# Attention weighed in one product of 128 columns in every third unit, with one column summed on GpSimd

## What was changed

In units with `lo == 0` and `kt % 3 == 0` the product with the low values is gone: one product takes 128 columns of `va` (64 high, the one, 63 low) and writes all 128 rows of `ps_y`. The low value of the last column is left over. GpSimd multiplies `ph` by it, per key, and adds this over the units of the round into `acc`, at last into `tail`; one product with `to_last` at the end of the round sums `tail` over the keys into row 63 of `ps_y`. `ph` gets a fourth buffer. After the round 128 rows are copied and turned back, and `finish` adds the low rows to the high ones: a copy, an addition and a multiplication where there was a multiplication. `diagonals` is placed among the new GpSimd work, and the block of zeros shrinks to one row per partition, repeated in the transfer.

```diff
--- before.py
+++ after.py
@@ -911,6 +911,7 @@
     MAXIMA_AHEAD = 9
     BLANKED_AT = range(8, 24)
     PREFETCHED_AT = 26
+    ONE_PASS_OF = 3
     BLANK = E * N // len(BLANKED_AT)
     PIECES_KV = ((0, 1), (1, 2), (2, 4), (4, 8))
     ROUNDS = [(0, c, b) for c in range(NC) for b in range(2)] + [(1, c, b) for c in reversed(range(NC)) for b in range(2)]
@@ -938,6 +939,12 @@
     assert plan[-1].stop == T
     closes = {begin[n + 1] - 1: n for n in range(R)}

+    one_pass = [lo == 0 and kt % ONE_PASS_OF == 0 for _, kt, lo in second]
+    passes_to = [sum(one_pass[:t + 1]) for t in range(T)]
+    adds_to = [sum(one_pass[s] and s not in begin for s in range(t + 1)) for t in range(T)]
+    diagonals_at = {max(0, begin[n] - MAXIMA_AHEAD + 1) if n != 2 else begin[n] - SPREAD_AHEAD - 1: n for n in range(2, R)}
+    assert len(diagonals_at) == R - 2
+
     with ExitStack() as ctx:
         m = Pool(nc, ctx)
         identb = m.sb("sa_identb", [P, P], BF16)
@@ -946,7 +953,7 @@
         late_q = m.sb("sa_late_q", [P, P], BF16)
         onesf = m.sb("sa_onesf", [P, P])
         ones = m.sb("sa_ones", [P, DA], F32R)
-        zeros = m.sb("sa_zeros", [P, BLANK // P * RW])
+        zeros = m.sb("sa_zeros", [P, RW])
         ks = [m.sb(f"sa_ks{g}", [P, N], F32R) for g in range(KV)]
         kb = [m.sb(f"sa_kb{g}", [DA, N], F32R) for g in range(KV)]
         va = [m.sb(f"sa_va{g}", [P, NT, VW], F32R) for g in range(KV)]
@@ -955,9 +962,14 @@
         mx = [m.sb(f"sa_mx{b}", [P, TPC, NC]) for b in range(2)]
         m4 = [m.sb(f"sa_m4{b}", [P, TPC]) for b in range(2)]
         dg = [m.sb(f"sa_dg{b}", [P, TPC, P], F32R) for b in range(2)]
-        ph = [m.sb(f"sa_ph{b}", [P, CH], F32R) for b in range(3)]
+        ph = [m.sb(f"sa_ph{b}", [P, CH], F32R) for b in range(4)]
         pl = [m.sb(f"sa_pl{b}", [P, CH], F32R) for b in range(3)]
-        ysb = m.sb("sa_ysb", [DA, CH])
+        acc = m.sb("sa_acc", [P, CH])
+        part = [m.sb(f"sa_part{b}", [P, CH]) for b in range(2)]
+        tail = [m.sb(f"sa_tail{b}", [P, CH], F32R) for b in range(2)]
+        to_last = m.sb("sa_to_last", [P, DA], F32R)
+        total = m.sb("sa_total", [P, TPC, D])
+        ysb = m.sb("sa_ysb", [P, CH])
         rec = m.sb("sa_rec", [P, TPC])
         yo = [m.sb(f"sa_yo{b}", [P, TPC, D]) for b in range(2)]
         ps_n = [m.bank(f"sa_ps_n{b}") for b in range(2)]
@@ -983,8 +995,12 @@
         ph_done = m.sem("sa_ph_done")
         pl_done = m.sem("sa_pl_done")
         p_used = m.sem("sa_p_used")
+        scaled = m.sem("sa_scaled")
+        added = m.sem("sa_added")
+        last_set = m.sem("sa_last_set")
         y_kept = m.sem("sa_y_kept")
         y_turned = m.sem("sa_y_turned")
+        total_done = m.sem("sa_total_done")
         rec_done = m.sem("sa_rec_done")
         y_done = m.sem("sa_y_done")
         stored = [m.sem(f"sa_stored{b}") for b in range(2)]
@@ -1033,7 +1049,7 @@
                     if n == BLANKED_AT.start:
                         sp.wait_ge(zeros_set, 1)
                     at = (n - BLANKED_AT.start) * BLANK
-                    sp.dma_start(io["sorted_rows"][at:at + BLANK, :].rearrange("(p r) f -> p (r f)", p=P), zeros[:]).then_inc(blanked, 16)
+                    sp.dma_start(io["sorted_rows"][at:at + BLANK, :].rearrange("(p r) f -> p r f", p=P), spread(zeros[:], 1, BLANK // P)).then_inc(blanked, 16)
                 if n == PREFETCHED_AT:
                     for tile, name in ((keep.ident, "ident"), (keep.wr, "w_r"), (keep.wo, "w_o"), (keep.ln2, "ln2"), (keep.plan, "plan")):
                         src = io[name].rearrange("(k p) o -> p k o", p=P) if name in ("w_r", "w_o") else io[name]
@@ -1061,16 +1077,38 @@
                 for it in range(TPC):
                     pool.tensor_scalar(dg[n % 2][:, it, :], ident[:], m4[n % 2][:, it:it + 1], -1.0, ALU.mult, ALU.mult).then_inc(diag_done, 1)

+            def add_last(t):
+
+                n, kt, _ = second[t]
+                low = va[ROUNDS[n][0]][:, kt, 2 * DA - 2:2 * DA - 1].bitcast(F32)
+                weights, i = ph[t % 4][:].bitcast(F32), passes_to[t] - 1
+                is_first, is_last = t == begin[n], not any(one_pass[t + 1:begin[n + 1]])
+                to = tail[n % 2] if is_last else acc
+                if is_first and n >= 2:
+                    pool.wait_ge(p_used, begin[n - 1])
+                if i > 0:
+                    pool.wait_ge(scaled, i)
+                    pool.wait_ge(added, adds_to[t - 1])
+                pool.wait_ge(ph_done, t + 1)
+                pool.tensor_scalar(to[:] if is_first else part[i % 2][:], weights, low, 1.0, ALU.mult, ALU.mult).then_inc(scaled, 1)
+                if not is_first:
+                    pool.wait_ge(scaled, i + 1)
+                    pool.tensor_tensor(to[:], part[i % 2][:], acc[:], ALU.add).then_inc(added, 1)
+
             for n in range(2):
                 diagonals(n)
-            for n in range(2, R):
-                diagonals(n)
+            for t in range(T):
+                if one_pass[t]:
+                    add_last(t)
+                if t in diagonals_at:
+                    diagonals(diagonals_at[t])

         @block.tensor
         def _(pe):
             pe.wait_ge(const_in, 16)
             pe.wait_ge(cast_in, 48)
             pe.wait_ge(ones_set, 3)
+            pe.wait_ge(last_set, 2)

             def first_pass(f):
                 n, it, kc, cols = first[f]
@@ -1115,23 +1153,30 @@
                 if t == begin[n] and n > 0:
                     pe.wait_ge(y_kept, n)
                 pe.wait_ge(ph_done, t + 1)
+                if one_pass[t]:
+                    pe.matmul(ps_y[:, lo:CH], va[g][:, kt, 0:P], ph[t % 4][:, lo:CH], start=t == begin[n], stop=False, skip_group_check=True)
+                    return
                 out = ps_y[0:DA, lo:CH]
-                pe.matmul(out, va[g][:, kt, 0:DA], ph[t % 3][:, lo:CH], start=t == begin[n], stop=False)
-                pe.matmul(out, va[g][:, kt, DA:2 * DA], ph[t % 3][:, lo:CH], start=False, stop=False)
+                pe.matmul(out, va[g][:, kt, 0:DA], ph[t % 4][:, lo:CH], start=False, stop=False, skip_group_check=True)
+                pe.matmul(out, va[g][:, kt, DA:2 * DA], ph[t % 4][:, lo:CH], start=False, stop=False, skip_group_check=True)

             def weigh_low(t):
                 n, kt, lo = second[t]
                 g = ROUNDS[n][0]
+                if t + 1 == begin[n + 1]:
+                    pe.wait_ge(scaled, passes_to[t])
+                    pe.wait_ge(added, adds_to[t])
+                    pe.matmul(ps_y[0:DA, :], to_last[:], tail[n % 2][:], start=False, stop=False, skip_group_check=True)
                 pe.wait_ge(pl_done, t + 1)
                 pe.matmul(ps_y[0:DA, lo:CH], va[g][:, kt, 0:DA], pl[t % 3][:, lo:CH], start=False,
-                          stop=t + 1 == begin[n + 1]).then_inc(p_used, 1)
+                          stop=t + 1 == begin[n + 1], skip_group_check=True).then_inc(p_used, 1)

             def turn_back(n):
                 pe.wait_ge(y_kept, n + 1)
                 if n > 0:
                     pe.wait_ge(y_done, n)
                 for it in range(TPC):
-                    last = pe.transpose(ps_x[:, it * DA:(it + 1) * DA], ysb[:, it * P:(it + 1) * P], ident[0:DA, 0:DA])
+                    last = pe.transpose(ps_x[:, it * P:(it + 1) * P], ysb[:, it * P:(it + 1) * P], ident[:])
                 last.then_inc(y_turned, 1)

             for n in range(2):
@@ -1178,7 +1223,7 @@
                 act.wait_ge(p_used, begin[n + 1])
                 if n > 0:
                     act.wait_ge(y_turned, n)
-                act.activation(ysb[:], ps_y[0:DA, :], ACT.Copy).then_inc(y_kept, 1)
+                act.activation(ysb[:], ps_y[:], ACT.Copy).then_inc(y_kept, 1)

             keep_shift(0)
             for t in range(T):
@@ -1192,7 +1237,9 @@
                 act.wait_ge(exp_done, t + 1)
                 if t >= 3:
                     act.wait_ge(p_used, t - 2)
-                act.activation(ph[t % 3][:, lo:CH], ps_s[t % 3][:, lo:CH], ACT.Copy).then_inc(ph_done, 1)
+                if t >= 4:
+                    act.wait_ge(scaled, passes_to[t - 4])
+                act.activation(ph[t % 4][:, lo:CH], ps_s[t % 3][:, lo:CH], ACT.Copy).then_inc(ph_done, 1)
             keep_sums(R - 1)

         @block.vector
@@ -1210,20 +1257,27 @@

             def finish(n):
                 dve.wait_ge(y_turned, n + 1)
-                px = ps_x[:, 0:TPC * DA].rearrange("p (t d) -> p t d", d=DA)
+                px = ps_x[:].rearrange("p (t d) -> p t d", d=P)
                 dve.reciprocal(rec[:].unsqueeze(2), px[:, :, D:DA]).then_inc(rec_done, 1)
+                dve.tensor_copy(total[:], px[:, :, 0:D]).then_inc(total_done, 1)
+                dve.wait_ge(total_done, 2 * n + 1)
+                dve.tensor_tensor(total[:, :, 0:D - 1], total[:, :, 0:D - 1], px[:, :, DA:P], ALU.add).then_inc(total_done, 1)
                 dve.wait_ge(rec_done, n + 1)
```

(9 more changed lines are left out.)

## The computation

```python
k = jnp.repeat(k, NREP, axis=1)
v = jnp.repeat(v, NREP, axis=1)
scores = jnp.einsum('bhtd,bhsd->bhts', q, k) / jnp.sqrt(jnp.float32(HD))
causal = jnp.tril(jnp.ones((Tx, Tx), dtype=bool))
scores = jnp.where(causal[None, None], scores, jnp.float32(-1e+30))
att = jax.nn.softmax(scores, axis=-1)
y = jnp.einsum('bhts,bhsd->bhtd', att, v).transpose(0, 2, 1, 3).reshape(Bx, Tx, Cx)
```

## Where the time went without the edit

| | before |
|---|---|
| median of 3 runs | 2576.89 us |
| profiled execution, its time | 2574.28 us |
| profiled execution, its span | 2572.5 us |
| TensorE busy | 2271.2 us (88%) |
| VectorE busy | 2117.1 us (82%) |
| ScalarE busy | 1928.3 us (75%) |
| GpSimd busy | 402.6 us (16%) |
| granted TensorE clock, mean | 0.946 |

### One profiled run, no edit

How to read it: one execution, slowest core, us unless ns; L and a number is a source line. 1 busy time by engine, 2 the same in 40 slices (tenths; PEclk the granted TensorE clock), 3 DMA queues, 4 the chain that set the end, 5 groups by cost and what they waited for, 6 DMA issues and landing times. The chain is left out here.

```text
span 2572.5 us, 46373 instructions
## 1 busy us (share of the span) xinstructions
PE 2271.2 (88%) x17567; PEld 1943.9 (76%) x17567; DVE 2117.1 (82%) x3633; ACT 1928.3 (75%) x3308; POOL 402.6 (16%) x446
## 2 busy tenths in 40 slices
PE   6379999999999859599999999999974499999997
PEld 5379999999999848466666666666653399999997
DVE  4889999999999967588999988888758277777775
ACT  2589999999999635477888888888866267666674
POOL 0000000000000000100000000000117445554443
PEclk8789999999999979799999999999986699999999
DMA  6013233324312057640222121222123856666663
GB/s 157 2 50 76 54 72 79 67 55 95 66 45 55 9 163 208 172 121 17 85 84 85 43 85 43 85 85 93 46 77 105 229 177 214 214 205 198 202 210 98
DMA packets 110020, 271.78 MB, mean 106 GB/s; under 512 B 27808, under 2 KB 72864, under 8 KB 98016
## 3 DMA queue, kind: packets, MB, share of 16 engines
q0 software_dynamic: 33072, 153.41, 21.9%
q1 hardware_dynamic: 76720, 115.27, 14.7%
HBM read 218.66 MB, written 83.67 MB: 118 GB/s over the span
## 5 line engine op out<-in xcount | busy, mean ns | idle before, releaser
L530 ACT ACTIVATE ga_above<-ga_s1b,s 128x512 bf16<-128x512 f32 x1024 | 635.8, 709 | 39.4 <-DVE ga_pos L601 32.9
L507 PE MATMUL ga_acc<-ge,ga_pos 128*128 128x195 bf16 x4096 | 393.4, 249 | 75.9 <-DVE ga_pos L601 72.6
L1203 DVE TENSOR_REDUCE sa_mx<-sa_ps_n 128x1 f32<-128x512 f32 (+2 forms) x576 | 369.1, 645 | 106.1 <-PE sa_ps_n L1086 60.2
L507 PEld LDWEIGHTS ga_acc<-ge,ga_pos 128*128 128x128 bf16 x4096 | 352.6, 98 | 79.1 <-DVE ga_pos L601 74.6
L507 PE MATMUL ga_acc<-gf,ga_neg 128*128 128x195 bf16 x4096 | 393.7, 249 | 14.7 <-DVE ga_neg L607 14.6
L1187 ACT ACTIVATE sa_ps_s<-sa_ps_s 128x512 f32<-128x512 f32 (+1 forms) x576 | 316.3, 549 | 116.9 <-PE sa_ps_s L1107 93.6
L1226 DVE TENSOR_TENSOR sa_pl<-sa_ps_s,sa_ph 128x512 fp32r<-128x512 f32 (+1 forms) x576 | 365.0, 636 | 10.5 <-ACT sa_ph L1195 9.8
L507 PEld LDWEIGHTS ga_acc<-gf,ga_neg 128*128 128x128 bf16 x4096 | 349.3, 98 | 27.5 <-DVE ga_neg L607 24.3
L1195 ACT ACTIVATE sa_ph<-sa_ps_s 128x512 fp32r<-128x512 f32 (+1 forms) x576 | 323.6, 562 | 16.9
L601 DVE TENSOR_TENSOR ga_pos<-ga_above,edge 128x2048 bf16<-128x2048 bf16 x216 | 261.9, 1213 | 8.1 <-ACT ga_above L530 7.3
L607 DVE TENSOR_TENSOR ga_neg<-ga_pos,edge 128x2048 bf16<-128x2048 bf16 x216 | 261.8, 1212 | 0.0
(11 more groups left out here) (311 smaller groups left out, 4855.7 us busy)
## 6 DMA issues: line engine op xcount, KB each, us to landing
sorted_rows<-sa_zeros SPq DMA_DIRECT2D x16, 2120.0 KB, 7.6
edge<-adj POOLq DMA_DIRECT2D x27, 1024.0 KB, 8.0
ga_s1b<-s_rows SPq DMA_DIRECT2D x32, 256.0 KB, 4.5
sa_qa<-q_high SPq DMA_DIRECT2D x64, 128.0 KB, 3.3
ga_edge<-adj POOLq DMA_DIRECT2D x5, 1024.0 KB, 9.5
va<-pq_va SPq DMA_DIRECT2D x16, 260.0 KB, 5.4
gp_space<-x SPq DMA_DIRECT2D x8, 512.0 KB, 4.4
ga_out<-x SPq DMA_DIRECT2D x8, 512.0 KB, 4.1
```

What stands on the lines that cost most here:

```text
L507: last = pe.matmul(acc[h % 2][:, it * 512 + r * GW:it * 512 + (r + 1) * GW], mask[:, n % MASKS, j, it * P:(it + 1) * P], g[:, jt * H + h, ...
L530: last = act.activation(above[quad % ABOVES][:, j, :], s1b[:, h, :], ACT.Relu, bias=keep.s[:, QUAD * n + j, 0, h:h + 1])
L1203: dve.tensor_reduce(mx[n % 2][:, it, kc:kc + 1], ps_n[f % 2][:, 0:cols], AX.X, ALU.max).then_inc(part_max[f % 2], 1)
```

## On the chip

Run time stayed within half a per cent, up by 0.40%.

The changed kernel takes 2586.89 us (median of 5 runs, 2586.09 to 2588.41), the kernel before 2576.89 us on the same chip (5 runs, 2571.72 to 2580.61). The ratio is 1.0040, 95% interval 1.0025 to 1.0055: slower by 0.4%, where no change or a small gain was forecast.

The account below looks back on a forecast made before the run. The prediction took TensorE to bound the attention stage: 32.5 us from 140 net products less 4 us for transposes left 28 us; 26 us lost between rounds left 2 us of gain, so 2574 us, range 2556 to 2595 us.

Parts of the forecast that it names:

- this cost: Between rounds: a copy and an addition before the multiplication stop TensorE 0.8 to 0.9 us more each, 26 us in all.
- TensorE sets the pace: Attention stage: TensorE is busy over 99% of 1200 to 1800 us, VectorE only 84 to 91%.
- VectorE and GpSimd can follow in the middle of a round: Per unit VectorE needs 1.2 us against about 1.32; GpSimd has ample idle time for two operations per three units.
- the gain of 28 us on TensorE: Attention rounds: 140 net products fewer save 32.5 us, wider transposes cost 4 us, leaving 28 us.
- The closing products and the wider transposes: TensorE additions: one product ending each of 32 rounds, 7.4 us, and transposes of 128 columns for 65, 4 us.
- the fear of GpSimd: GpSimd's 128x512 operations slow VectorE's subtraction by 0.1 us in some 200 units, about 2595 us; chance of slower 0.30.
- scaling by width from the small one: GpSimd's new operations: 1.2 to 1.5 us each, scaled from 0.375 us for 128 columns.

## Looking back

### Why the prediction was wrong

**The main cause.** The longer finish made the rounds 24.0 us longer, and the removed products, less what was added on TensorE, made them only 15.5 us shorter. After a round VectorE has to finish the last round's output between two subtractions. The change put a copy and an addition of 128x256 in front of the multiplication, and the subtraction of the fourth unit started 0.82 us later (1.37 us after the reciprocal for 0.55 us). TensorE has that subtraction's product next in its list and stood still: 30.9 us of idle time in 31 waits, where it was 1.3 us in 6. The fourth units together are 24.0 us longer than before; without the sums on GpSimd it is 21.6 us, so 2.4 us of the 24.0 are GpSimd holding up the finish. With the finish alone put back, the changed kernel took 2561.0 us instead of 2586.9 us, and the longer finish alone, put into the kernel before, took 2600.2 us instead of 2576.2 us. With the same finish spread over three units the time was 2568.6 us; the rounds were then still 6.6 us longer than with the short finish, so most of the cost is the burst and not the work.

**Right: this cost, in its mechanism and nearly in its size.** The prediction put it at 0.8 to 0.9 us a round and 26 us in all, because the low product already waited 0.55 us at its weight load. Measured are 24 to 26 us in the times, and 22.8 to 24.0 us in the rounds.

**Right in the main: TensorE sets the pace, and VectorE and GpSimd can follow in the middle of a round.** A shortened unit went from about 1.38 us to 1.16 us. The 112 shortened units from the seventh on are 22.9 us shorter, where 26.0 us were counted, and the units behind them 3.7 us longer.

**Wrong: the gain of 28 us on TensorE.** This is the step that failed. The prediction multiplied 0.23 us by all 172 removed products (40 us), less 32 added ones (7.4 us) and 4 us for wider transposes. The multiplication holds only where TensorE is what is waited for. With all added costs taken out, the removed products made the rounds 21 us shorter and not 40. Of the 19 us that are missing, 9 us belong to the 60 products in the first and the fourth unit of a round. The fourth unit is held by VectorE's finish, the same wait that the prediction itself read from the profile, and a shorter unit there only lengthens the wait: with the short finish it lasts 1.63 us with the product and 1.63 us without it, and TensorE's idle time before the low products grew from 1.3 to 6.6 us. In the first three units the products gave about 4 us where 7.4 us were counted; what else is waited for there is open (before the change TensorE's weight load waits in the first unit for ScalarE's copy of `ps_y`, 14.3 us in 28 waits). Left out alone in the kernel before, these 60 products gave 4.7 us instead of 14 us. The other 10 us are missing in the middle of the rounds: the shortened units gave 3.3 us too little, and the other units became 6.4 us longer. Most of this stands before the low product, whose weight load waits for VectorE's subtraction in 152 of the shortened units and the ones behind them, for 28 before; the sums on GpSimd have no part in that, since it is the same without them.

With the closing products, the wider transposes and the sums kept and the short finish, the rounds were 15.5 us shorter (796.7 to 781.2 us from the first round's end to the last's), where 28 us were forecast. 15.5 us of gain against 24.0 us of cost is the 8.5 us by which the rounds became longer.

**Smaller terms.** The closing products and the wider transposes, with the sums on GpSimd, cost 5.6 us together, the difference between the rounds with them and without (781.2 and 775.6 us); 11.4 us were counted for the first two, and no run parts them. That term was too large, and hid a part of the error in the gain. The profiled execution also starts the stage worse, by 3.9 us: 1.2 us before the stage, the rest with TensorE longer at its lower level of 1.2 GHz. How much of that belongs to the change is open; in the profile with only the finish put back the first round ended 0.7 us earlier than in the kernel before, so it is not tied to what the change does in the rounds.

**Wrong in its mechanism: the fear of GpSimd.** The way to a slower time was to be a subtraction slowed by GpSimd. The subtraction was not slowed (680 and 681 ns). What GpSimd slowed was the new multiplication, whose inputs both lie in SBUF: 1.50 us once instead of 0.43 us, 2.5 us over the 32 rounds. Taking the sums out left the time where it was, 2588.6 us, since the 2.4 us that the rounds gained went into a later start. The measured time lies inside the stated range, 2556 to 2595 us, by luck: its upper bound rests on this slowing, which did not happen.

### What to carry to other kernels

Removed work is worth its duration only in the units where its engine is the one waited for: go through the stage by position and count the removed instructions that fall beside a wait for another engine as little or nothing. An engine with 10% of idle time still stops the pace when extra work is put in one piece between two links of the chain; spread over neighbouring links, the same work cost 18 us less here. An operation that used to read PSUM and now reads two SBUF tiles can be held up by GpSimd's work (1.50 us for 0.43 us here), so new work on GpSimd and a new SBUF copy should be priced together.

### What the runs showed of the hardware

A VectorE multiplication of 128x256 with both inputs in SBUF took up to 1.50 us beside a GpSimd addition of 1.28 us that had begun 0.06 us earlier, 0.44 to 0.82 us in nine executions and 0.43 us in the others. A subtraction of 128x512 with one input in PSUM kept its 680 ns. GpSimd's multiplication by a scalar took 697 ns for 128x512 and 375 ns for 128x128, so scaling by width from the small one (to 1.2 us or more, as the prediction did) puts it far too high; its two-input addition took 1291 ns. Three VectorE operations of 0.39, 0.42 and 0.43 us, the second and third each waiting for the one before, behind a reciprocal held the engine for 1.37 us in a row, and for 1.06 us when other work lay between them. In the two kernels with a GpSimd memset ahead of the diagonals and no sums these started 5.5 and 5.8 us after their input, with no wait in the profile that explains it; the cause of that is open.
